# Later write-backs of cast weights, one ring slot per chunk, and layer 1's transposes one K,V,R group later

## What was changed

Slots 2 and 3 are cast one chunk longer, so that each of chunks 1 to 4 writes back one slot. A unit's write-back is issued after three further loop steps of SyncE, not two. `x1_flip` moves from groups 0 and 1 to 1 and 2, `e_flip` from 2 and 3 to 3 and 4; the evictions, differences, squares, window weights and GpSimd's statistics move with them by one group.

```diff
-    BF_FROM = (2, 3, 3, 4)
+    BF_FROM = (2, 3, 4, 5)
...
-                write_back(c if u >= 2 else c - 1, (u - 2) % NU)
+                write_back(c if u >= 3 else c - 1, (u - 3) % NU)
...
-                    elif u == 5:
+                    elif u == 6:
                         window_stats(c - 1)
...
-                    if eb < 2:
-                        x1_flip(c - 1, 2 * eb)
-                        x1_flip(c - 1, 2 * eb + 1)
-                    elif eb < 4:
-                        e_flip(c - 1, 2 * eb - 4)
-                        e_flip(c - 1, 2 * eb - 3)
+                    if 1 <= eb < 3:
+                        x1_flip(c - 1, 2 * eb - 2)
+                        x1_flip(c - 1, 2 * eb - 1)
+                    elif 3 <= eb < 5:
+                        e_flip(c - 1, 2 * eb - 6)
+                        e_flip(c - 1, 2 * eb - 5)
...
+            kv(c, 1)
             diffs(L, 0)
             diffs(L, 1)
-            kv(c, 1)
+            kv(c, 2)
             diffs(L, 2)
             diffs(L, 3)
-            kv(c, 2)
+            kv(c, 3)
             dif_evict(L, 0)
             dif_evict(L, 1)
-            kv(c, 3)
+            kv(c, 4)
             dif_evict(L, 2)
             dif_evict(L, 3)
-            for eb in range(4, DB):
+            for eb in range(5, DB):
                 kv(c, eb)
...
-                    if eb < 2:
-                        x1_evict(L, 2 * eb)
-                        x1_evict(L, 2 * eb + 1)
-                    elif 3 <= eb < 5:
-                        square(L, 2 * eb - 6)
-                        square(L, 2 * eb - 5)
-                    elif eb == 6:
+                    if 1 <= eb < 3:
+                        x1_evict(L, 2 * eb - 2)
+                        x1_evict(L, 2 * eb - 1)
+                    elif 4 <= eb < 6:
+                        square(L, 2 * eb - 8)
+                        square(L, 2 * eb - 7)
+                    elif eb == 7:
                         weights(L)
```

## The program it belongs to

```python
xn = layernorm(x)
k, v, r = xn @ Wk.T, xn @ Wv.T, sigmoid(xn @ Wr.T)
# scan over rows: wkv = state + exp(time_first)*k*v ; state = decay*state + k*v
s = (r * wkv) @ Wo.T
g = silu((silu(xn @ wg.T) * (xn @ wu.T)) @ wd.T)      # int32 weights / 127
x = x + s * g
xn = layernorm(x)
diffs = xn[1:] - xn[:-1]                              # windows of 8, weighted by position and size
s = weighted_mean(0.6 * normed + 0.4 * softmax(2 * sims(normed, guidance)) @ guidance)
g = silu(xn @ (ternary(weight) * scale).T)
x = x + s * g
```

## Where the time went without the edit

| what | value |
|---|---|
| time, three runs | 1855.95, 2042.69, 2128.98 us |
| profiled execution, its own time | 1855.71 us |
| its span, slowest core | 1854.1 us |
| spans of the 8 cores | 1844.0 to 1854.1 us |
| TensorE busy | 1774.8 us (96%) |
| VectorE, ScalarE, GpSimd busy | 726.5, 521.9, 251.6 us |
| K,V,R matmuls (L526) | 341.4 us over 1536, 64 groups of 24 |
| gate and up matmuls (L573) | 686.9 us over 3072 |
| transposes of normalized tiles (L390) | 43.8 us busy, 46.1 us idle before |

### One profiled run, no edit

One profiled execution on the slowest core, in us unless ns is written; L12 is line 12 of the kernel. 1 busy time (PEld: TensorE's weight loads), 2 busy tenths in 40 slices (PEclk: granted clock), 3 DMA queues, 4 the chain that ended last, 5 costly groups with the idle time before them and its releaser, 6 DMA issues.

```text
span 1854.1 us, 25587 instructions; the slowest of 8 cores (1844.0 to 1854.1 us)
## 1 busy us (share of the span) xinstructions
PE 1774.8 (96%) x8894; PEld 827.2 (45%) x8894; DVE 726.5 (39%) x1247; ACT 521.9 (28%) x775; POOL 251.6 (14%) x527
## 2 busy tenths in 40 slices
PE   5998999999999899999999999999999999999976
PEld 2444444444444344444444444444444444444432
DVE  2353635333253342533434324442335434253233
ACT  2332232222323123232233223322233213323123
POOL 1101121112110111101101102001110111010022
PEclk9999999999999999999999999999999999999988
DMA  8999889897899867567444444345343353434401
GB/s 161 203 200 195 150 154 186 180 186 165 172 238 191 192 155 187 139 208 180 153 139 154 133 156 141 123 157 161 135 156 124 130 182 123 151 104 138 145 1 46
DMA packets 48220, 287.16 MB, mean 155 GB/s; under 512 B 5728, under 2 KB 6112, under 8 KB 25056
## 3 DMA queue, kind: packets, MB, share of 16 engines
q1 hardware_dynamic: 35856, 203.71, 33.1%
q0 software_dynamic: 12096, 81.79, 27.0%
q10 hardware_dynamic: 144, 0.03, 0.0%
HBM read 323.26 MB, written 44.04 MB: 198 GB/s over the span
## 4 chain that ended last, share of the span: by engine, by line
PE 88%; DMA 4%; DVE 3%; issue 2%; POOL 2%; ACT 1%; POOLq 0%; DVEq 0%; SPq 0%; ACTq 0%
PE ps L573 34%; PE ps L526 16%; PE ps L635 15%; PE ps L620 6%; PE ps L463 6%; PE ps L500 3%; PE ps L444 3%; PE ps L390 2%; DMA ring<-w_gu 1%; DMA tg<-wlT 1%; DMA xb<-x 1%; PE ps L495 1%; PE ps L491 1%; DVE bst L684 1%; POOL p_y L292 1%
## 5 line engine op out<-in xcount | busy, mean ns | idle before, releaser
L573 PE MATMUL ps<-xn0T,ring 128*128 128x512 bf16 x3072 | 686.9, 380 | 10.1 <-DMA ring<-w_gu 5.2
L573 PEld LDWEIGHTS ps<-xn0T,ring 128*128 128x128 bf16 x3072 | 299.4, 98 | 368.5 <-issue 17.1
L526 PE MATMUL ps<-xn0T,ring 128*128 128x512 bf16 x1536 | 341.4, 382 | 1.4 <-ACT xn0T L940 1.4
L635 PE MATMUL ps<-ring,h 128*128 128x512 bf16 x1536 | 336.4, 379 | 0.0
L837 DVE TENSOR_TENSOR h<-ps,sgt 128x512 bf16<-128x512 f32 x192 | 132.6, 690 | 484.6 <-PE ps L573 388.6
L1051 ACT ACTIVATE sgt<-ps 128x512 bf16<-128x512 f32 x192 | 114.6, 597 | 462.2 <-PE ps L573 461.9
L526 PEld LDWEIGHTS ps<-xn0T,ring 128*128 128x128 bf16 x1536 | 150.1, 99 | 179.1 <-issue 6.9
L635 PEld LDWEIGHTS ps<-ring,h 128*128 128x128 bf16 x1536 | 149.4, 98 | 176.3
L463 PE MATMUL ps<-wl_tern,xn1T 128*128 128x512 bf16 x512 | 116.9, 382 | 0.0
L620 PE MATMUL ps<-ring,trs 128*128 128x512 bf16 x512 | 115.2, 384 | 0.0
L712 DVE TENSOR_TENSOR kvs<-ps,kc 128x512 bf16<-128x512 f32 x64 | 44.1, 690 | 179.2 <-PE ps L526 179.2
(11 more groups left out here) (136 smaller groups left out, 1287.7 us busy)
## 6 DMA issues: line engine op xcount, KB each, us to landing
ring<-b_gu SPq DMA_DIRECT2D x60, 1024.0 KB, 5.8
ring<-w_gu POOLq DMA_DIRECT2D x36, 1024.0 KB, 15.5
ring<-b_kvr SPq DMA_DIRECT2D x40, 768.0 KB, 4.2
ring<-b_d SPq DMA_DIRECT2D x28, 1024.0 KB, 5.5
ring<-w_d POOLq DMA_DIRECT2D x20, 1024.0 KB, 12.5
ring<-w_kvr POOLq DMA_DIRECT2D x24, 768.0 KB, 9.9
out<-tg SPq DMA_DIRECT2D x32, 512.0 KB, 6.7
b_gu<-ring SPq DMA_DIRECT2D x12, 1024.0 KB, 12.0
```

The costliest lines, as they stand in the source:

```text
L526: m = e.matmul(ps[:, KVR_BANKS[n % 6], :], wv[:, k, i, :], xn0T[:, i, :], start=(i == 0), stop=(i == DB - 1))
L573: m = e.matmul(ps[:, (2 * hb + k) % 4, :], wv[:, hb % 2, k, i, :], xn0T[:, i, :], start=(i == 0), stop=(i == DB - 1))
L635: m = e.matmul(ps[:, j, :], h_sb[:, 8 * v + b, j * 128:(j + 1) * 128], wv[:, b, :], start=(v == 0 and b == 0), stop=(v == 2 and b == 7))
```

## A guess before measuring

The prediction took TensorE to bound the kernel, busy 1774.8 of 1854.1 us. From 1856 us it took 11 us for the transposes and 6 us for the write-backs, and added 4 us for late fills and window weights: 1843 us, range 1829 to 1860.

## On the chip

Change in run time: -0.99%.

The change made the kernel faster: 1836.03, 1837.49 and 1838.51 us against 1855.95 and 1855.62 us, a ratio of 0.9901 with a 95% interval of 0.9872 to 0.9929, some 18 us. The 1843 us of the prediction lay in the right direction, 5.5 us short of the gain.

The account below looks back on a forecast made before the run.

Parts of the forecast that it names:

- the transposes' term: At each chunk's first K,V,R group, TensorE's waits for the normalized tile, 12.2 us, nearly all go: 11 us off.
- The wait for x: Loads of x queue in SyncE behind write-backs awaiting casts; most of TensorE's 7.1 us wait goes: 6 us off.
- The charge of 4 us for late fills: In chunks 2 to 4, slot fills some 6 us late and window weights a group later add 4 us.
- the way to 1875 us: Strongest opposite case: late fills make TensorE wait 3 us at each of about 12 units, outweighing the 17 us gain.

## Review

### Why the prediction fell short

The main cause of the measured outcome is the move of layer 1's transposes by one K,V,R group. With it alone the kernel took 1840.51 us, a ratio of 0.9917 (15.4 us), against 0.9901 (18 us) with the whole change. The new slots and write-back distance alone gave 0.9986 (2.6 us).

**The step that failed: the transposes' term was mis-sized.** The prediction priced it at 11 us, by the waits alone (12.2 us over the seven boundaries); measured alone it gave 15.4 us. The waits did go: TensorE's waits for the layer 1 tile fell from 19.9 us in ten to 7.6 us in three. But where the clock fell a wait cost more than its own length. TensorE before, at the beginning of chunk 2 and then of chunk 3, on core 2 (start, length, instruction, idle before it):

```profile
452.67 0.61 PE L390 MATMUL ps<-identb,xnt 128*128 128x128 bf16 x8 [2.69 <-DVE xnt L695]
453.11 5.34 PE L526 MATMUL ps<-xn0T,ring 128*128 128x512 bf16 x24
...
680.95 0.61 PE L390 MATMUL ps<-identb,xnt 128*128 128x128 bf16 x8
683.95 1.01 PE L390 MATMUL ps<-identb,xnt 128*128 128x128 bf16 x8 [2.39 <-DVE xnt L695]
684.75 6.66 PE L526 MATMUL ps<-xn0T,ring 128*128 128x512 bf16 x24
...
692.14 5.34 PE L526 MATMUL ps<-xn0T,ring 128*128 128x512 bf16 x24
```

After a wait of 2.39 us the next 24 matmuls took 6.66 us, and 24 like them a group later 5.34; after the wait of 2.69 us a chunk earlier they took 5.34 at once, so not every such wait is followed by a slow stretch. Stretches of that core before and with the transposes alone (length, busy time of PE, PEld, DVE, ACT and POOL, granted clock, DMA share, GB/s):

```profile
640.00:660.00 20.00, 15.24 (x71) 7.20 (x72) 9.02 (x17) 5.39 (x8) 2.94 (x8) 0.83 0.85 157
660.00:680.00 20.00, 20.00 (x94) 9.11 (x93) 6.22 (x13) 2.97 (x5) 2.59 (x8) 1.00 0.55 191
680.00:700.00 20.00, 17.61 (x111) 9.35 (x109) 10.75 (x17) 6.80 (x9) 5.82 (x17) 0.91 0.55 149
```

```profile
660.00:680.00 20.00, 19.89 (x105) 9.57 (x105) 12.83 (x23) 7.16 (x11) 8.34 (x25) 1.00 0.49 127
680.00:700.00 20.00, 19.89 (x128) 10.54 (x129) 7.41 (x12) 7.44 (x12) 0.84 (x2) 1.00 0.67 203
```

Before, the granted clock of the stretch with that wait is 0.91, so part of it ran at 1.2 GHz and not 2.4: by estimate 9% of 20 us, 1.8 us beside the 2.4. Without the wait it is 1.00. The Trainium skill, page "TensorE: Matmul & The Clock Gate", section "HAM oscillation — how this bites in real kernels", describes this: a wait in which the clock falls is paid twice, in the wait and in the slow stretch after it. The trace agrees (0.91, 6.66 against 5.34 us).

The length of the K,V,R stage, from its first matmul to the first of gate and up, shows the whole of it (timeline of core 2, us):

| kernel | chunks 1 to 7 | sum | output stage, chunk 2 |
|---|---|---|---|
| before | 47.6, 47.9, 49.2, 46.2, 46.2, 46.2, 46.6 | 329.9 | 66.8 |
| transposes alone | 45.0 in each | 315.0 | 65.7 |
| write-backs alone | 47.7, 49.2, 47.6, 47.6, 46.2, 46.2, 46.6 | 331.1 | 57.0 |
| after | 45.5, then 45.0 in each | 315.5 | 57.1 |

The transposes take 14.9 us off core 2's seven stages, where its waits there were 12.2 us; on core 5, with more boundaries at a lower clock, 18.1 us; over the eight cores 13.7 to 18.3 us, 16.1 in the mean. The 15.4 us of the timed runs lie within. The stages of all cores before show the price: of the 24 waits of 2.4 to 2.7 us (chunks 1 to 3), 16 stand in a stage of 49.2 to 49.5 us and eight in one of 47.5 to 47.9 us. Against the 45.0 us without a wait they cost 4.2 us or more where the clock fell and 2.5 to 2.9 us where it did not; the 32 waits of 1.1 to 1.4 us in chunks 4 to 7 cost 1.2 to 1.6 us.

**The wait for x: the wait was right, its reason was not.** The prediction said that the loads of x stood in SyncE's queue behind write-backs that waited for their casts, and took off 6 us. The wait of TensorE at that boundary went on every core, and on core 2 chunk 2's output stage fell from 66.8 to 57.1 us, 9.7 us for a wait of 7.1, again with a granted clock of 0.83 after it. But SyncE did not hold the load up: it was issued when TensorE had released a ring slot, at 617.56 us before and 614.40 us after, on a kernel already some 5 us ahead, and landed in 21.4 and 9.6 us. Its landing was what was slow, with a write-back ahead of it in the queue and a cast of GpSimd beside it. Putting the load ahead of that one write-back, or holding that one cast back until x was in, each took TensorE's wait away on all eight cores. How the DMA engines share the three transfers, no run here shows. The wait was also not 7.1 us everywhere: by core it was 0.9 to 7.1 us, 4.1 us in the mean, so 6 us was too much for it as a wait.

**The charge of 4 us for late fills was not due.** It was set for fills of the ring that come late behind a write-back, and for the window weights, which come a group later. GpSimd does stand behind write-backs more: from 468 to 1160 us its casts wait for them 112.2 us after (50.9 + 36.9 + 24.4, the slowest core) against 25.3 us before. TensorE does not feel it: on the slowest core it waits for no fill between 240 and 1740 us, on the others at most 2.1 us, and no core waits there for the window weights. Three units of work lie between a refill and its use. The forecast of 3 us at each of 12 units, the way to 1875 us, did not show anywhere. The write-backs did cost something, elsewhere. Slot 3's cast in chunk 4 delays GpSimd's deviations, and without the moved transposes the wait at that boundary grows from 1.1 to 2.4 us; with them that stage is 45.0 us. And from the last matmul to the end of the span it takes 12.4 us, not 11.3, wherever the slots are changed.

**Luck in the sum.** The 6 us off and the 4 us charged leave 2 us for the write-backs, and alone they gave 2.6 us. That these are close is luck: the wait went for another reason than the one given, and the late fills that were charged did not come.

**What stays open.** With the write-backs alone the time fell by 2.6 us, though chunk 2's output stage lost 9.8 us on core 2 and 5.6 us in the mean of the cores. The new slots take part of it back: with the write-backs only issued a step later, the slots as before, the kernel took 1848.65 us (ratio 0.9961, 7.2 us), against 1852.3 us with both. Two pieces of that are known, the longer wait at chunk 4 and the 1.1 us at the end. The stretch from the last output stage's start to the last matmul is a third candidate: 119.4 to 122.1 us by core with the later write-backs alone, 121.2 to 121.8 us with both, but it also differs from core to core of one run with the granted clock, so its share is not shown. The moved transposes with later write-backs and the old slots were not run; whether the new slots gain or cost anything in the whole change stays open.

### What to carry to other kernels

Where TensorE is busy 96% of the span, look at its few waits first, and price each with the granted clock of the stretch behind it: a wait of 2.4 us cost 4.2 us here where the clock fell (the 49.2 us stage against 45.0) and 2.6 us where it did not (47.6). A wait for a tile that another engine writes in time anyway is cured by reading it one work group later, if whatever follows has slack. Where a load comes late, compare its issue and its landing before blaming the queue's order: here the issue still followed TensorE and the landing halved. Run the halves of a paired change apart: here one half of the write-backs' part gave 7.2 us, and 2.6 us with the other half added.

### What was not expected of the hardware

- A load of 512 KB took 21.4 us from issue to landing (13.3 to 21.4 us by core) with a write-back ahead of it and a cast that began 6 us later, but 11.3 us or less on every core with the first moved behind it and 13.2 us or less with the second held back: the two together cost more than either.
- A wait of TensorE as short as 2.4 us was followed by a stretch with a granted clock of 0.91, while four later boundaries of the same run with waits of 1.1 to 1.4 us kept 1.00. The length alone does not decide it: on the same core two earlier waits, of 2.5 and 2.7 us, kept 1.00 too, and over the eight cores the clock fell behind 16 of 24 waits of 2.4 to 2.7 us.
- Casting two ring slots one chunk longer made the end of the program 1.1 us longer on every core (12.4 against 11.3 us from the last matmul), in three kernels against five; the reason stays open.
